# A descriptor scratch of 32 KB per partition for GpSimd, and the room for it

## The chip, the cores and the metric

One NeuronCore of a Trainium2 chip runs the whole program: embedding lookup with three graph summaries, a long convolution, and a mixture of experts. The metric is the device time of one execution in microseconds. It is the median over repeated executions. A profiled execution gives, beside its time, the span from the first to the last instruction and a trace of every instruction and transfer.

## The reference

```python
# token stage: 64 batches of 128 tokens, width 192
emb = word_emb[ids] + pos_emb
g_j = relu((adj_j @ word_emb[gv_j]).mean(over rows) @ W_j.T + b_j)        # three graphs j, 16 wide each
h = layernorm(concat(emb, g_1, g_2, g_3) @ W_proj.T + b_proj) * gamma + beta
# convolution over the 128 positions, filter k made by a small sine network
h = h + fft_conv(layernorm(h), k) + bias * layernorm(h)
# experts: 8192 tokens, 8 experts, 2 of them for each token, hidden width 768
x = layernorm(h); top2, w = top_k(x @ Wr.T), softmax
h = h + sum_k w_k * (gelu(x @ Wi[e_k].T + bi) @ Wo[e_k].T + bo)
```

## The kernel before

The program is written by hand: five engine programs, each in a fixed order, that meet only through semaphores. No planner places waits, and two buffers that share memory are not ordered by anything but the semaphores in the text.

**The first stage** takes 16 tiles (NQ) of four batches each. GpSimd looks rows of the embedding table up with indirect transfers of 128 rows: four for the tokens (`emb_g`, L499) and twelve for the three graphs (`ev_g`, L507) in each tile, 256 in all. It holds itself back by waits on the landing of earlier ones (`emb_in`, `ev_in`), so that at most twelve are outstanding. VectorE sums the rows of the graphs' matrices (`row_sums`, L1093 and L1095). TensorE turns the tokens' rows around, applies the column means to the looked-up rows (L615, L616) and projects (L632, L633). ScalarE copies what TensorE turned into `xt0` and `xt1`. VectorE adds the position into `ys` (L1064) and normalizes it into `Hs` (L1072, L1075). Beside it the experts' weights are split into two bf16 halves: ScalarE makes the high half and VectorE the low one (`split_lo`, L1086 and L1087), one expert for every two tiles. VectorE's preparation before all this (from L965 on) copies constants, `iota_f` among them (L968), and clears buffers.

**The convolution** follows, 24 chunks of eight channels with the filter laid out as matrices; VectorE adds each chunk into `Hs` and gathers the statistics of the next normalization in `hstats` (L1130).

**The routing** scores every token, takes two experts (`best`, `pick`, `oh`), counts and ranks (`ohb`, `cum`), and makes the lists of rows to fetch and to add (`id_g`, `id_s`), all with small VectorE instructions, ScalarE's exponentials (`wsm`) and a few matmuls on one-hot matrices.

**The experts** take 71 tiles (NT) of 256 rows. For each tile GpSimd fetches two times 128 rows (`fetch`, L539) and adds two times 128 finished rows to the output by scatters that accumulate (`add_rows`, L548). The scatters of a tile wait for those of the tile before to land. TensorE multiplies up (L766 to L770) and down (L785 to L787).

[...]

In the kernel before every buffer of the first stage and of the routing has a place of its own:

```python
xt0 = sb("xt0", [128, 2, Q * 128])
xt1 = sb("xt1", [128, 2, Q * 128])
ys = sb("ys", [128, 2, Q, D])
...
hstats = sb("hstats", [128, B, XR, 6])
...
nc = bacc.Bacc("TRN2", target_bir_lowering=False, num_devices=1)
```

Of the kernel before, what the change touches and what calls it, by code (L numbers as in the profile page):

```python
# [6 lines left out]
B, S, D = 64, 128, 192  # L7
V = 30522
GRAPHS, GD = 3, 16
E, F = 8, 768  # L10
# [3 lines left out]
Q = 4  # L14
# [9 lines left out]
NC = NT * TS // 128  # L24
# [7 lines left out]
XR = D // D1  # L32
# [3 lines left out]
HALF = B // 2  # L36
# [6 lines left out]
TG = 16  # L43
TB = B // TG
# [12 lines left out]
def tower(nc, t, out):  # L57
    fp32, bf16, i32, u32 = mybir.dt.float32, mybir.dt.bfloat16, mybir.dt.int32, mybir.dt.uint32
    ALU, ACT, AX = mybir.AluOpType, mybir.ActivationFunctionType, mybir.AxisListType
    ctx = ExitStack()  # L60
    with ctx:
        def sb(name, shape, dt=fp32):
            return ctx.enter_context(nc.sbuf_tensor(name, shape, dt))
# [4 lines left out]
        def repeat(ap, at, n):  # L68

            dims = [list(d) for d in ap.ap]  # L70
            dims.insert(at, [0, n])
            return bass.AP(tensor=ap.tensor, offset=ap.offset, ap=dims)
# [38 lines left out]
        tri = sb("tri", [128, 128], bf16)  # L111
        ones_b = sb("ones_b", [128, 128], bf16)
        zero_f = sb("zero_f", [128, 2, D])
        iota_f = sb("iota_f", [128, 256])
        iota_r = sb("iota_r", [128, NC, 2], bf16)

        cst = sb("cst", [128, 128 + 128 + 256 + 128 + 1 + NC + 2 * TG])
# [25 lines left out]
        adj_s = sb("adj_s", [128, 2, GRAPHS, Q, 128])  # L143
        gt_s = sb("gt_s", [128, 2, KG])

        xt0 = sb("xt0", [128, 2, Q * 128])
        xt1 = sb("xt1", [128, 2, Q * 128])
        ys = sb("ys", [128, 2, Q, D])

        stats = sb("stats", [128, GRP, 6])  # L150
        mv = sb("mv", [128, GRP, 2])
# [26 lines left out]

        xnT = old_adj[:, 0:2 * 6 * 128].rearrange("p (a c n) -> p a c n", a=2, c=6)

        hstats = sb("hstats", [128, B, XR, 6])
        hmv = sb("hmv", [128, B, 2])
        seed = sb("seed", [128, 3, B])
        rev_e = sb("rev_e", [128, E])
        best = sb("best", [128, 4, HALF])
        pick = sb("pick", [128, 2, HALF, E])
        wsm = sb("wsm", [128, 4, B])

        rt = ev_g[:, :, :, :, :].rearrange("p a g q d -> p (a g q d)")
        toep = rt[:, 0:RING * CC * 128].rearrange("p (a c t) -> p a c t", a=RING, c=CC)  # L190
# [2 lines left out]
        def carve(n):  # L193
            at[0] += n
            assert at[0] <= 2 * GRAPHS * Q * D
            return rt[:, at[0] - n:at[0]]
# [5 lines left out]

        oh = carve(2 * E * B).rearrange("p (k b e) -> p k b e", k=2, e=E)
        sl = carve(E * B).rearrange("p (b e) -> p b e", e=E)
        ohb = sb("ohb", [128, E * B], bf16)
        cum = sb("cum", [128, E * B], bf16)

        def of_group(room, g):
            first, n = GROUPS[g]
# [3 lines left out]

        slot = carve(2 * B)
        sloti = carve(3 * 2 * B).bitcast(i32).rearrange("p (a k b) -> p a k b", a=3, k=2)
        slq = sb("slq", [128, TG, 2, TB], bf16)
        slp = sb("slp", [128, TG, 2, TB], bf16)
        cnti = sb("cnti", [128, 2, E], i32)

        row_k = sb("row_k", [128, NC])  # L220
        row_o = carve(NC)
        id_f = carve(NC)
        id_g = sb("id_g", [128, NC], i32)
        id_s = sb("id_s", [128, NC], i32)

        eidr = carve(1)
        eid = sb("eid", [1, NT], i32)
# [731 lines left out]
        def _(dve):  # L959
            v = nc.vector  # L960
# [4 lines left out]
            v.tensor_copy(ident[:, :], cst[:, 0:128])  # L965
            v.tensor_copy(identb[:, :], cst[:, 0:128])
            v.tensor_scalar(tri[:, :], cst[:, 128:256], -1.0, None, ALU.add)
            v.tensor_copy(iota_f[:, :], cst[:, 256:512])  # L968
            v.tensor_copy(iota_r[:, :, :], repeat(cst[:, 256:256 + NC], 2, 2))
            v.memset(ones_b[:, :], 1.0)  # L970
            v.memset(zero_f[:, :, :], 0.0)
# [53 lines left out]
            for h in range(2):  # L1025
                e = slice(h * E, (h + 1) * E)
# [109 lines left out]
            for c in range(per, NCH):  # L1136
                add_conv(c // RING, c % RING)
                fence()
                r, k = c // per - 1, c % per
# [257 lines left out]
```

How the kernel before makes its waits and increments, by code:

```python
        def after(eng, semaphore, value):  # L81
            if not isinstance(value, int) or value > 0:
                eng.wait_ge(semaphore, value)
# [259 lines left out]
        def store_expert(eng, e):  # L344
            eng.wait_ge(w_lo, e + 1)
            eng.dma_start(blob_d[bass.ds(e, 1), :, :].rearrange("e p x -> p (e x)"), blob[:, :]).then_inc(w_out, 16)
# [1 line left out]
        @block.sync  # L348
# [39 lines left out]
                sp.dma_start(bi, t["bi"][bass.ds(e, 1), :, :].rearrange("e p x -> p (e x)")).then_inc(w_in, 16)  # L388
                sp.dma_start(bo,
                              t["bo"][bass.ds(e, 1), :, :].rearrange("e o x -> o (e x)").to_broadcast([128, D])).then_inc(w_in, 16)
            load_adj(0, 0)
            load_adj(1, 1)
            load_expert(0)
            with sp.Fori(0, NQ // 2 - 1) as it:
                for p in range(2):
                    sp.wait_ge(colsum, 2 * it + p + 1)
                    load_adj(2 * it + p + 2, p)
                sp.wait_ge(w_out, 16 * (it + 1))
                sp.sem_inc(sp_turn, 1)
                load_expert(it + 1)
            sp.wait_ge(kready, 2)
            sp.dma_start(kpad_d[0:D0, :], kT[:, 0, :]).then_inc(kpad_stored, 16)
            sp.dma_start(kpad_d[D0:D, :], kT[0:D1, 1, :]).then_inc(kpad_stored, 16)
            sp.wait_ge(kpad_stored, 32)
# [3 lines left out]
                sp.dma_start(toep[:, s, :, :], src).then_inc(toep_in[s], 16)  # L413
            sp.wait_ge(gvec, NQ)
            for s in range(RING):
# [29 lines left out]
            sp.wait_ge(w_out, 16 * E)
            sp.wait_ge(xrow_out, 16 * NG)
```

## Time and profile before

| | |
|---|---|
| median of 3 runs | 1026.73 us (1025.55 to 1028.08) |
| profiled execution | 1028.28 us, of which the span is 1026.2 us |
| TensorE, busy share of the span | 84% |
| GpSimd, busy share | 67% |
| VectorE, busy share | 62% |
| ScalarE, busy share | 49% |
| GpSimd's queue of transfers | 53.26 MB, 27.4% of the 16 DMA engines' span |
| mean granted TensorE clock | 0.84 of full speed |

PE is TensorE, DVE is VectorE, ACT is ScalarE and POOL is GpSimd. A busy share is an average over the whole span, whose stages have different limits. [...] A line such as L507 is a line of the kernel before. "Issue" in front of an instruction is idle time in which the engine waited for nothing that the profile shows.

### The profile page before, as it was taken

How to read it: one execution, taken by the hardware profiler on the slowest of the kernel's cores; microseconds unless marked ns; L12 is line 12 of the kernel's file. 1: busy time of each engine (PE TensorE's matmuls, PEld its weight loads, DVE VectorE, ACT ScalarE, POOL GpSimd, SP SyncE). 2: the span in 40 equal slices, each digit the busy share in tenths (PEclk: the TensorE clock that was granted, in tenths of full speed). 3: DMA queues.
4: the chain of work that ended last, by engine and by line, in shares of the span. 5: the costliest groups of instructions: out<-in, count | busy, mean ns of one | idle time of the engine just before them, and what ended most of it. 6: DMA issues, size and time to landing. Idle time of an engine off the chain costs nothing.

```text
span 1026.2 us, 21916 instructions
## 1 busy us (share of the span) xinstructions
PE 862.7 (84%) x7384; PEld 817.0 (80%) x7384; DVE 636.3 (62%) x1995; ACT 506.9 (49%) x1200; POOL 682.7 (67%) x600
## 2 busy tenths in 40 slices
PE   3959899888887849980769999899899999999993
PEld 2959889877877839880558999799889989999993
DVE  3267767766766557899835655455556656656662
ACT  1122331232212425686845666566566666666661
POOL 6777777777777200379057888677768878788864
PEclk9956566666566669995589999999999999999997
DMA  7436737647456449726726446834764464444442
GB/s 248 117 116 209 223 106 242 189 138 248 135 189 199 117 120 289 225 90 157 207 53 166 63 61 132 214 55 62 199 140 63 60 171 64 62 59 61 59 45 30
DMA packets 99526, 138.06 MB, mean 135 GB/s; under 512 B 13427, under 2 KB 81174, under 8 KB 97398
## 3 DMA queue, kind: packets, MB, share of 16 engines
q0 software_dynamic: 39552, 53.26, 27.4%
q1 hardware_dynamic: 58886, 73.40, 23.4%
q10 hardware_dynamic: 1008, 10.34, 2.7%
q8 instruction: 49, 0.80, 0.3%
q14 instruction: 31, 0.25, 0.1%
HBM read 98.14 MB, written 38.82 MB: 133 GB/s over the span
## 4 chain that ended last, share of the span: by engine, by line
PE 37%; POOL 25%; DMA 13%; issue 12%; DVE 8%; ACT 3%; DVEq 2%; POOLq 0%; SPq 0%; ACTq 0%
POOL ev_g L507 16%; DMA out<-Hs,id_s 6%; POOL emb_g L499 5%; PE bank L785 5%; PE bank L787 5%; PE bank L786 5%; PE bank L766 4%; PE bank L770 3%; PE bank L769 3%; PE bank L767 3%; PE bank L768 3%; POOL out L548 3%; DMA emb_g<-in_word_emb,ids_i 2%; DMA ev_g<-in_word_emb,ids_i 2%; DVE hstats L1130 2%
## 5 line engine op out<-in xcount | busy, mean ns | idle before, releaser
L950 ACT ACTIVATE Hs<-bank,U 128x256 bf16<-128x256 f32 x426 | 214.1, 503 | 178.0 <-PE bank L770 178.0
L548 POOL DMA_INDIRECT out<-Hs,id_s x142 | 235.8, 1661 | 61.9 <-issue 48.9
L1317 DVE TENSOR_TENSOR Hs<-Hs 128x512 bf16<-128x512 f32 x213 | 147.6, 693 | 175.9 <-ACT Hs L951 159.5
L507 POOL DMA_INDIRECT ev_g<-in_word_emb,ids_i x192 | 189.6, 988 | 66.3 <-issue 56.1
L951 ACT ACTIVATE Hs<-bank,U 128x256 f32<-128x256 f32 x426 | 216.5, 508 | 0.0
L785 PE MATMUL bank<-U,Hs 128*128 128x192 bf16 x852 | 210.0, 247 | 0.3 <-issue 0.3
L787 PE MATMUL bank<-U,Hs 128*128 128x192 bf16 x852 | 208.8, 245 | 0.0
L786 PE MATMUL bank<-U,Hs 128*128 128x192 bf16 x852 | 208.5, 245 | 0.0
L539 POOL DMA_INDIRECT blob<-xtab_d,id_g x142 | 142.2, 1002 | 93.9 <-DVE Hs L1317 36.6
L766 PE MATMUL bank<-blob,U 128*128 128x256 bf16 x426 | 117.0, 275 | 16.5 <-issue 14.1
L767 PE MATMUL bank<-blob,U 128*128 128x256 bf16 x426 | 116.9, 274 | 0.0
L770 PE MATMUL bank<-blob,U 128*128 128x256 bf16 x426 | 116.9, 274 | 0.0
L769 PE MATMUL bank<-blob,U 128*128 128x256 bf16 x426 | 116.9, 274 | 0.0
L768 PE MATMUL bank<-blob,U 128*128 128x256 bf16 x426 | 116.8, 274 | 0.0
L615 PE MATMUL bank<-cs,ev_g 128*128 128x1 f32 x384 | 91.3, 307 | 12.4 <-DMA ev_g<-in_word_emb,ids_i 12.4
L615 PEld LDWEIGHTS bank<-cs,ev_g 128*128 128x128 f32 x384 | 83.8, 269 | 13.2 <-DMA ev_g<-in_word_emb,ids_i 13.2
L616 PE MATMUL bank<-cs,ev_g 128*128 128x1 f32 x384 | 92.2, 309 | 0.0
L616 PEld LDWEIGHTS bank<-cs,ev_g 128*128 128x128 f32 x384 | 85.3, 274 | 0.0
L786 PEld LDWEIGHTS bank<-U,Hs 128*128 128x128 bf16 x852 | 83.6, 98 | 0.0
L785 PEld LDWEIGHTS bank<-U,Hs 128*128 128x128 bf16 x852 | 82.8, 97 | 0.5 <-issue 0.5
L787 PEld LDWEIGHTS bank<-U,Hs 128*128 128x128 bf16 x852 | 82.6, 97 | 0.0
L499 POOL DMA_INDIRECT emb_g<-in_word_emb,ids_i x64 | 63.9, 998 | 23.3 <-issue 18.9
(213 smaller groups left out, 1600.8 us busy)
## 6 DMA issues: line engine op xcount, KB each, us to landing
adj_s<-in_adj SPq DMA_DIRECT2D x48, 256.0 KB, 8.0
ev_g<-kpad_d SPq DMA_DIRECT2D x24, 512.0 KB, 5.9
U<-blob_d SPq DMA_DIRECT2D x14, 771.0 KB, 5.0
wst<-in_wsrc SPq DMA_DIRECT2D x8, 1344.0 KB
blob_d<-blob ACTq DMA_DIRECT2D x7, 1443.0 KB
U<-blob_d SPq DMA_DIRECT2D x14, 672.0 KB
xtab_d<-U SPq DMA_DIRECT2D x4, 1552.0 KB, 13.2
out<-Hs SPq DMA_DIRECT2D x4, 1536.0 KB, 12.8
```

The source lines that it names most:

```text
L507: pool.indirect_dma_start(ev_g[:, p, j, b, :], None, t["word_emb"], bass.IndirectOffsetOnAxis(ap=ids_i[:, 1 + j, i * Q + b:i * Q + b + 1], ...
L548: pool.indirect_dma_start(out, bass.IndirectOffsetOnAxis(ap=id_s[:, 2 * q + h:2 * q + h + 1], axis=0), yo[:, q % RX, h, :], None, compute_ ...
L615: mm(bank[3][:, k:k + 1], ev_g[:, p, j, b, 0:D0], cs[:, p, k:k + 1], start=True, stop=True)
L616: last = mm(bank[3][:, 16 + k:17 + k], ev_g[:, p, j, b, D - 128:D], cs[:, p, k:k + 1], start=True, stop=True)
L766: mm(ps, hi[:, a], x0, start=True, stop=False)
L767: mm(ps, hi[:, a], x2, start=False, stop=False)
L769: mm(ps, hi[:, r], x1, start=False, stop=False)
L785: mm(ps, hh[w][:, f, n], hi[:, c], start=f == 0, stop=False)
L786: mm(ps, hh[w][:, f, n], lo[:, c], start=False, stop=False)
L787: last = mm(ps, hl[w][:, f, n], hi[:, c], start=False, stop=f == FC - 1)
L950: f(hh[w][:, d, :], ps, ACT.Gelu, bias=bi[:, d:d + 1])
L951: last = f(hf[w][:, d, :], ps, ACT.Gelu, bias=bi[:, d:d + 1])
```

## The change

The scratch is set to 32768 bytes of each partition. To make room, `xt0`, `xt1` and `ys` become slices of one tensor `room`, and eleven buffers of the later stages (`hstats`, `hmv`, `seed`, `best`, `pick`, `wsm`, `ohb`, `cum`, `slq`, `slp`, `row_k`) and the two lists `id_g` and `id_s` are cut out of the same tensor from its start. `iota_f`, which nothing reads, goes, and with it its copy on VectorE. Shapes, steps, semaphores and the order of all other instructions stay.

```diff
-        iota_f = sb("iota_f", [128, 256])
...
-        xt0 = sb("xt0", [128, 2, Q * 128])
-        xt1 = sb("xt1", [128, 2, Q * 128])
-        ys = sb("ys", [128, 2, Q, D])
+        room = sb("room", [128, 2 * 2 * Q * 128 + 2 * Q * D])
+        xt0 = room[:, 0:2 * Q * 128].rearrange("p (a n) -> p a n", a=2)
+        xt1 = room[:, 2 * Q * 128:4 * Q * 128].rearrange("p (a n) -> p a n", a=2)
+        ys = room[:, 4 * Q * 128:].rearrange("p (a q d) -> p a q d", a=2, q=Q)
+        at_r = [0]
+
+        def carve_r(n):
+            at_r[0] += n
+            assert at_r[0] <= 4 * Q * 128 + 2 * Q * D
+            return room[:, at_r[0] - n:at_r[0]]
...
-        hstats = sb("hstats", [128, B, XR, 6])
-        hmv = sb("hmv", [128, B, 2])
-        seed = sb("seed", [128, 3, B])
+        hstats = carve_r(B * XR * 6).rearrange("p (b r x) -> p b r x", b=B, r=XR)
+        hmv = carve_r(B * 2).rearrange("p (b x) -> p b x", b=B)
+        seed = carve_r(3 * B).rearrange("p (k b) -> p k b", k=3)
...
-        ohb = sb("ohb", [128, E * B], bf16)
-        cum = sb("cum", [128, E * B], bf16)
+        ohb = carve_r(E * B // 2).bitcast(bf16)
+        cum = carve_r(E * B // 2).bitcast(bf16)
...
-        id_g = sb("id_g", [128, NC], i32)
-        id_s = sb("id_s", [128, NC], i32)
+        id_g = carve_r(NC).bitcast(i32)
+        id_s = carve_r(NC).bitcast(i32)
...
-            v.tensor_copy(iota_f[:, :], cst[:, 256:512])
...
-    nc = bacc.Bacc("TRN2", target_bir_lowering=False, num_devices=1)
+    nc = bacc.Bacc("TRN2", target_bir_lowering=False, num_devices=1, dynamic_dma_scratch_size=32768)
```

## Rows read from the trace of the kernel before

**Rows 1.** Busy us (instructions) by stretch: PE, PEld, DVE, ACT, POOL; then PEclk, DMA, GB/s.
```profile
0.00:349.00 349.00, 281.32 (x1432) 272.47 (x1432) 223.22 (x884) 87.22 (x175) 253.74 (x260) 0.68 0.56 176
...
516.00:888.00 372.00, 352.18 (x3789) 329.97 (x3790) 209.40 (x472) 238.07 (x636) 280.43 (x214) 0.99 0.52 106
888.00:1026.20 138.20, 121.35 (x1326) 114.84 (x1323) 73.60 (x167) 80.81 (x216) 96.88 (x70) 0.96 0.39 52
```

**Rows 2.** The chain by line: from 3 to 349 us, then from 888 to 1026.
```profile
by line: POOL ev_g L507 46.1%; issue 22.5%; POOL emb_g L499 15.4%; DMA emb_g<-in_word_emb,ids_i 6.6%; DMA ev_g<-in_word_emb,ids_i 6.3%; PE bank L615 1.6%; PE bank L616 1.5%; ACT gt_s L832 0.1%; POOLq L84 0.0%
...
by line: DMA out<-Hs,id_s 48.1%; POOL out L548 23.5%; issue 14.9%; POOL blob L539 8.1%; POOLq L61 1.3%; POOLq L546 0.3%
```

**Rows 3.** GpSimd's groups, whole span: busy us, mean ns, idle before by releaser.
```profile
L548 POOL DMA_INDIRECT out<-Hs,id_s x142 | 235.8, 1661 | 61.9 <-issue 48.9 <-DMA out<-Hs,id_s 13.0
L507 POOL DMA_INDIRECT ev_g<-in_word_emb,ids_i x192 | 189.6, 988 | 66.3 <-issue 56.1 <-DMA emb_g<-in_word_emb,ids_i 5.4 <-DMA ev_g<-in_word_emb,ids_i 4.2
L539 POOL DMA_INDIRECT blob<-xtab_d,id_g x142 | 142.2, 1002 | 93.9 <-DVE Hs L1317 36.6 <-DVEq L1301 28.6 <-issue 23.5
L499 POOL DMA_INDIRECT emb_g<-in_word_emb,ids_i x64 | 63.9, 998 | 23.3 <-issue 18.9 <-DMA ids_i<-in_ids 2.7 <-DMA ev_g<-in_word_emb,ids_i 1.7
```

**Rows 4.** GpSimd's timeline: start, duration in us, idle before. Gathers 3, 8, 112, 114, 140, 255.
```profile
5.89 0.94 POOL L499 DMA_INDIRECT emb_g<-in_word_emb,ids_i  x1 [0.30 <-issue]
...
12.12 1.02 POOL L507 DMA_INDIRECT ev_g<-in_word_emb,ids_i  x1 [0.30 <-issue]
...
150.71 1.36 POOL L507 DMA_INDIRECT ev_g<-in_word_emb,ids_i  x1 [0.30 <-issue]
...
153.64 1.21 POOL L499 DMA_INDIRECT emb_g<-in_word_emb,ids_i  x1 [0.30 <-issue]
...
188.49 2.17 POOL L507 DMA_INDIRECT ev_g<-in_word_emb,ids_i  x1 [0.30 <-issue]
...
341.36 0.95 POOL L507 DMA_INDIRECT ev_g<-in_word_emb,ids_i  x1 [0.30 <-issue]
```

**Rows 5.** GpSimd alone, the gathers' first and last quarter: busy us (instructions), PEclk, DMA, GB/s.
```profile
3.00:88.00 85.00, 63.61 (x64) 0.81 0.57 177
...
260.00:346.00 86.00, 62.31 (x64) 0.62 0.52 164
```

**Rows 6.** VectorE's timeline: start, duration in us.
```profile
12.04 0.29 DVE L968 COPY iota_f<-cst 128x256 f32<-128x256 f32 x1
12.24 0.30 DVE L969 CAST iota_r<-cst 128x284 bf16<-128x284 f32 x1
...
149.43 1.82 DVE L1086 TENSOR_TENSOR blob<-wst,blob 128x1536 bf16<-128x1536 f32 x1 [2.28 <-ACT blob L850]
...
153.46 0.56 DVE L1095 TENSOR_TENSOR adj_s<-adj_s 128x384 f32<-128x384 f32 x1
...
188.08 1.76 DVE L1086 TENSOR_TENSOR blob<-wst,blob 128x1536 bf16<-128x1536 f32 x1 [2.44 <-ACT blob L850]
```

**Rows 7.** The chain in order of time: start, us, what.
```profile
12.12 6.41 DMA ev_g<-in_word_emb,ids_i
...
356.82 0.34 PE bank L633 x2
...
364.06 0.66 DVE ys L1072 x2
...
394.71 1.11 DVE hstats L1130 x8
```

**Rows 8.** GpSimd's timeline over one tile of the last stretch.
```profile
910.95 1.80 POOL L548 DMA_INDIRECT out<-Hs,id_s  x1 [0.30 <-issue]
913.05 1.59 POOL L548 DMA_INDIRECT out<-Hs,id_s  x1 [0.31 <-issue]
914.94 1.02 POOL L539 DMA_INDIRECT blob<-xtab_d,id_g  x1 [0.30 <-issue]
916.27 0.98 POOL L539 DMA_INDIRECT blob<-xtab_d,id_g  x1 [0.30 <-issue]
```

More of the change, by code:

```diff
@@ L179, in tower @@
         xnT = old_adj[:, 0:2 * 6 * 128].rearrange("p (a c n) -> p a c n", a=2, c=6)
-        hstats = sb("hstats", [128, B, XR, 6])
-        hmv = sb("hmv", [128, B, 2])
-        seed = sb("seed", [128, 3, B])
+        hstats = carve_r(B * XR * 6).rearrange("p (b r x) -> p b r x", b=B, r=XR)
+        hmv = carve_r(B * 2).rearrange("p (b x) -> p b x", b=B)
+        seed = carve_r(3 * B).rearrange("p (k b) -> p k b", k=3)
         rev_e = sb("rev_e", [128, E])
-        best = sb("best", [128, 4, HALF])
-        pick = sb("pick", [128, 2, HALF, E])
-        wsm = sb("wsm", [128, 4, B])
+        best = carve_r(4 * HALF).rearrange("p (k b) -> p k b", k=4)
+        pick = carve_r(2 * HALF * E).rearrange("p (k b e) -> p k b e", k=2, b=HALF)
+        wsm = carve_r(4 * B).rearrange("p (k b) -> p k b", k=4)
         rt = ev_g[:, :, :, :, :].rearrange("p a g q d -> p (a g q d)")
@@ L215, in tower @@
         sloti = carve(3 * 2 * B).bitcast(i32).rearrange("p (a k b) -> p a k b", a=3, k=2)
-        slq = sb("slq", [128, TG, 2, TB], bf16)
-        slp = sb("slp", [128, TG, 2, TB], bf16)
+        slq = carve_r(TG * TB).bitcast(bf16).rearrange("p (g k t) -> p g k t", g=TG, k=2)
+        slp = carve_r(TG * TB).bitcast(bf16).rearrange("p (g k t) -> p g k t", g=TG, k=2)
         cnti = sb("cnti", [128, 2, E], i32)
-        row_k = sb("row_k", [128, NC])
+        row_k = carve_r(NC)
         row_o = carve(NC)
         id_f = carve(NC)
-        id_g = sb("id_g", [128, NC], i32)
-        id_s = sb("id_s", [128, NC], i32)
+        id_g = carve_r(NC).bitcast(i32)
+        id_s = carve_r(NC).bitcast(i32)
         eidr = carve(1)
```

## The prediction

> **What bounds the kernel now.** I read the busy time by stretch first, then the chain of waits in each stretch, then GpSimd's own groups and its timeline. The span is 1026.2 us. By stretch [rows 1], the lookup stage (0 to 349 us) keeps POOL busy for 253.7 of 349.0 us and PE for 281.3, at a granted clock of 0.68, so PE's busy figure there is partly slowness. The chain decides: in that stage 46.1% of it is L507, 15.4% L499, 22.5% "issue", and PE's two graph lines have 1.6 and 1.5% [rows 2]. So stage one ends when GpSimd has issued its 256 gathers. From 516 to 888 us PE is busy for 352.2 of 372.0 us at 0.99 and sets the pace (POOL 280.4). In the last 138 us the chain is scatters and their landings, 48.1% and 23.5% [rows 2]; there GpSimd issues four transfers per 256-row tile back to back.
>
> [...] The four groups [rows 3]: 192 and 64 gathers of 988 and 998 ns mean, 142 fetches of 1002 ns, 142 scatters of 1661 ns. The idle time ahead of stage one's gathers is mostly "issue": 56.1 us ahead of L507 and 18.9 ahead of L499 [rows 3], 0.30 us at a time [rows 4].
>
> **The change part by part.** No wait, semaphore or transfer is added, moved or removed; one VectorE instruction goes.
>
> (a) *A deeper scratch.* It can save only what GpSimd now loses because the scratch is full. Three places could hold that loss: the duration of a gather, the gap ahead of it, and the waits for landings.
>
> Duration and gap: the third gather, when hardly anything has been written, takes 0.94 us with 0.30 idle ahead; the next to last, number 255, takes 0.95 with 0.30 [rows 4]. By quarters of the stage, 64 gathers take 63.61 us and the last 64 take 62.31 [rows 5]. A cost of a filling scratch would be missing at first and then stay; here nothing is missing at first, and the last quarter is the cheapest. All gathers together exceed 256 x 0.947 by 11.1 us (189.6 + 63.9 - 242.4 [rows 3]). That surplus is the upper bound of what a full scratch could cost in this stage. But it sits in about thirty gathers, and I compared their times with VectorE's: number 112 (150.71, 1.36 us) runs under L1086, 114 (153.64, 1.21) under the row sum L1095, 140 (188.49, 2.17) under the next L1086 [rows 4, 6]. L1086 comes once in two tiles, and with it the pattern returns every 30 gathers or so. These are two engines in each other's way, which no scratch mends. The lower bound is zero, and I take zero, since each gather over 1.05 us, the first of all apart, has its VectorE row.
>
> [...]
>
> Landings: GpSimd waits 5.4 + 4.2 + 1.7 = 11.3 us for its own gathers in stage one [rows 3]. The first of them is the landing of gather 8, 6.41 us [rows 7], with only a dozen transfers ever written; so it isn't room that is short there, it is the transfer itself that is late. The kernel itself never lets more than twelve gathers be outstanding, by its waits on emb_in and ev_in, and these stay. Bounds: 0 to 11.3 us, I take 0.
>
> In the fetch and scatter part, one late tile shows a scatter of 1.80 us, the next of 1.59, then two fetches of 1.02 and 0.98, with 0.30 ahead of each [rows 8]: the same fixed gap and no stall for room. Again zero.
>
> (b) *iota_f goes.* L968 runs at 12.04 for 0.29 us and the next starts at 12.24, so VectorE's preparation is 0.20 us shorter [rows 6]. Gather 8, at 12.12, is 1.02 instead of 0.95 us under it [rows 4]: 0.07 us. After it GpSimd waits for a landing anyway (6.41 us), which hides this; without that cover it would be 0.07 us. The row sums behind the preparation come up to 0.20 us earlier, and gathers 13 and 14 run under them. Bounds 0 to 0.3 us; I take 0.2. [...]
>
> (c) *Shared places.* room's first owners are done before its second ones start: the last projection at 356.82 us, the last ys at 364.06, the first hstats row at 394.71 [rows 7]. The writers and readers are ordered by semaphores that were there before, so sharing puts no wait anywhere: zero. Moving tensors changes addresses, not shapes or steps; I know no row that prices an address, and take zero.
>
> Sum: 1028.28 us (the profiled execution: span 1026.2 and 2.1 around it) - 0.2 = 1028.1 us. That execution lies 1.55 us above the median of the runs, so against the median: 1026.73 - 0.2 = 1026.5 us. About 0.3%, or 3.1 us, is what a measurement of this kernel can tell from no change.
>
> **The rivals.**
>
> *The scratch was full after all (faster).* Then the surplus of 11.1 us, the landing waits of 11.3 us, or both, fall. The smaller of them wholly gone gives 1026.7 - 11.1 = 1015.6 us; half of it 1021. For it: stage one and the last stretch are bound by GpSimd. Against it: the flat quarters, and the VectorE rows. 7 in 100.
>
> *A deeper scratch costs GpSimd more per transfer (slower).* If its program does work in proportion to the transfers that it still holds, a ring twice as deep holds more, and each issue grows. The place: 256 gathers of stage one and some 70 transfers of the last stretch [rows 1], 326 on the chain. It decides from 3.1 us / 326 = 9.5 ns each; with 20 ns it gives 1026.7 + 6.5 = 1033 us. In the middle PE's slack would hide most of it. [...] 6 in 100.
>
> *The collisions fall otherwise.* VectorE's start moves by 0.2 us against GpSimd's. The seven gathers under L1086 pay between 0.41 (number 112) and 1.22 us (number 140) over 0.95 [rows 4]; if all went from one end to the other that is 7 x 0.81 = 5.7 us, and from the present mixture about half, 2.9 us either way, 1023.6 to 1029.4. The landing waits can pass some of that on or swallow it. Over 0.3% each way: 3 in 100 faster, 4 slower.
>
> *The setting does nothing.* The ring keeps its depth and only the reserved room grows. The time is the same as in my forecast, so it shares its chance.
>
> **How the numbers follow.** No measurable change, with or without an effect of the setting: 0.80; faster 0.10 (7 + 3); slower 0.10 (6 + 4). The prediction is the likeliest case, 1026.5 us. Its own range is the spread of the runs before, 1025.5 to 1028.1, widened by the collisions to 1023.6 and 1029.4. The range for 8 times in 10 takes in the runs' spread on top of the collisions, 1.2 below and 1.4 above: 1022.4 to 1030.8, rounded to 1022.5 and 1030.8; it leaves out most of the two GpSimd rivals.
>
> **What the profile of the changed kernel would show.** Right: gathers of 0.94 to 0.95 us with 0.30 us ahead, long ones still under L1086 and L1095, L507 and L499 means within 1% of 988 and 998 ns; stage one ending at 349 us within 2; scatters of 1.6 to 1.8 us; no L968; hstats still first touched some 30 us after the last ys. Wrong on the scratch: gathers under L1086 that are no longer long, or landing waits well below 11.3 us, with stage one ending before 345 us. Wrong the other way: the shortest gather over 0.96 us or the gap over 0.31, or growth from the first quarter to the last. Wrong on the sharing: a wait of VectorE or ACT ahead of hstats, pick or wsm that isn't there now. What would make the prediction wrong is above all a loss that the first gathers already pay, for which the rows before show no contrast.

## The result and the profile after: 0.6% slower

The changed kernel takes 1033.27 us (median of 42 runs, 1028.4 to 1041.5), the kernel before on the same chip 1026.9 us (42 runs). The ratio is 1.006 with a 95% interval of 1.0045 to 1.0074: 0.6% slower, some 6.4 us. The predicted 1026.5 us and the range up to 1030.8 both miss it. The profiled execution took 1033.1 us with a span of 1030.9, against 1028.28 and 1026.2 before; so the two traces show 4.8 us of the loss. Lines of GpSimd, TensorE and ScalarE now stand six further down, those of VectorE five.

By stretch (columns as in [rows 1]), the changed kernel:

```profile
0.00:349.00 349.00, 285.81 (x1430) 276.76 (x1431) 221.66 (x878) 87.09 (x173) 253.24 (x260) 0.67 0.57 176
516.00:888.00 372.00, 352.65 (x3789) 330.29 (x3790) 208.33 (x473) 238.19 (x636) 277.56 (x212) 0.98 0.51 105
888.00:1030.90 142.90, 121.27 (x1325) 114.77 (x1322) 73.72 (x167) 80.81 (x216) 101.94 (x73) 0.94 0.39 52
```

TensorE is busy as long in every stretch, to within 2% (285.8, 352.7 and 121.3 us against 281.3, 352.2 and 121.4). Only GpSimd's numbers move: 212 of its instructions instead of 214 lie between 516 and 888 us, and 73 instead of 70 come after. It has fallen behind. Its groups (columns as in [rows 3]):

```profile
L554 POOL DMA_INDIRECT out<-Hs,room x142 | 236.7, 1667 | 73.1 <-issue 69.2 <-DMA out<-Hs,room 2.4 <-DVE Hs L1335 1.5
L513 POOL DMA_INDIRECT ev_g<-in_word_emb,ids_i x192 | 189.8, 988 | 67.4 <-issue 56.1 <-DMA emb_g<-in_word_emb,ids_i 6.0 <-DMA ev_g<-in_word_emb,ids_i 4.7
L545 POOL DMA_INDIRECT blob<-xtab_d,room x142 | 142.8, 1006 | 87.4 <-issue 33.8 <-DVEq L1306 29.7 <-DVE Hs L1322 23.3
L505 POOL DMA_INDIRECT emb_g<-in_word_emb,ids_i x64 | 63.2, 988 | 23.4 <-issue 18.3 <-DMA ids_i<-in_ids 2.7 <-DMA ev_g<-in_word_emb,ids_i 2.4
```

Against [rows 3], no group's mean grew by more than 6 ns (988 and 988 ns for the gathers, 1006 for a fetch, 1667 for a scatter). What grew is the idle time ahead of the scatters, 73.1 instead of 61.9 us, and within it "issue": time in which GpSimd waited for nothing that the profile shows, 69.2 instead of 48.9. Part of these 20 us is a change of label only: waits for a landing that the view put under "DMA out" before (13.0 us, now 2.4) stand under "issue" now. Idle time ahead of the fetches shrank, from 93.9 to 87.4 us.

The new idle time can be found. GpSimd's timeline (start, duration, what, idle before) around the first scatter of tile 29, the kernel before:

```profile
736.73 1.02 POOL L539 DMA_INDIRECT blob<-xtab_d,id_g  x1 [0.98 <-DVE Hs L1317]
738.06 0.98 POOL L539 DMA_INDIRECT blob<-xtab_d,id_g  x1 [0.30 <-issue]
739.34 1.63 POOL L548 DMA_INDIRECT out<-Hs,id_s  x1 [0.30 <-issue]
```

and the changed kernel, with VectorE's scaling of the rows that this scatter adds (L1335, from VectorE's timeline) ahead of it:

```profile
738.58 0.65 DVE L1335 TENSOR_SCALAR Hs<-Hs,wk 128x192 f32<-128x192 f32 x2
...
737.92 1.02 POOL L545 DMA_INDIRECT blob<-xtab_d,room  x1 [0.30 <-DVE Hs L1322]
739.25 0.98 POOL L545 DMA_INDIRECT blob<-xtab_d,room  x1 [0.30 <-issue]
743.16 1.62 POOL L554 DMA_INDIRECT out<-Hs,room  x1 [2.93 <-issue]
```

The rows are ready at 739.23, the scatters of the tile before have landed by 739.6 (their landing events in the trace), the fetch ends at 740.23: all that this scatter may wait for is there. It starts 2.93 us later, where 0.30 is usual. The same happens once more, at the first scatter of tile 58; of the kernel before, the same place is shown first:

```profile
936.02 0.98 POOL L539 DMA_INDIRECT blob<-xtab_d,id_g  x1 [0.30 <-DMA out<-Hs,id_s]
937.31 1.80 POOL L548 DMA_INDIRECT out<-Hs,id_s  x1 [0.30 <-issue]
```

```profile
940.62 0.98 POOL L545 DMA_INDIRECT blob<-xtab_d,room  x1 [0.30 <-issue]
944.54 1.62 POOL L554 DMA_INDIRECT out<-Hs,room  x1 [2.94 <-issue]
```

A third, of 0.88 us beyond the usual gap, stands at tile 15 (transfer 329 of GpSimd's 540). About 0.1 of it belongs to a landing: a scatter that waits for the landing of the pair before usually starts 0.74 to 0.78 us after it. I call the idle time that neither the usual gap nor any wait in the program explains a **stall**: here 0.8, 2.63 and 2.64 us. The kernel before has one too, of 0.8 us, at the first scatter of tile 66 (transfer 531), where 0.74 us behind the landing are usual and 1.54 pass; the scatter of the next tile is shown behind it:

```profile
992.06 1.57 POOL L548 DMA_INDIRECT out<-Hs,id_s  x1 [3.55 <-issue]
...
998.17 1.56 POOL L548 DMA_INDIRECT out<-Hs,id_s  x1 [2.68 <-DMA out<-Hs,id_s]
```

Then the **lag**: the start of a tile's first scatter less the end of VectorE's scaling of that tile. Before, it is 1.3 us in most tiles up to 50 and 3.1 at tile 69. In the changed kernel the stall at tile 15 is made up by tile 17, and the lag is 1.3 at tile 28. It is 3.9 at 29, moves between 4.7 and 9.2 up to tile 43, stands at 6.6 from 44 to 57, and is 9.2 at 58 and at 69. It never comes back to 1.3. The end, before (VectorE's last scaling and GpSimd's last pair of scatters):

```profile
1010.40 0.55 DVE L1330 TENSOR_SCALAR Hs<-Hs,wk 128x192 f32<-128x192 f32 x2
...
1017.06 1.55 POOL L548 DMA_INDIRECT out<-Hs,id_s  x1 [2.77 <-issue]
```

and after:

```profile
1010.32 0.55 DVE L1335 TENSOR_SCALAR Hs<-Hs,wk 128x192 f32<-128x192 f32 x2
...
1022.96 1.55 POOL L554 DMA_INDIRECT out<-Hs,room  x1 [2.70 <-issue]
```

The last rows are finished at the same time, 1010.95 and 1010.87. The last pair of scatters starts 6.1 us later before, 12.1 us later after. These 5.9 us are the loss; the last landing gave 1.2 of them back (9.1 us from there to the end of the span before, 7.9 after).

That the three stalls add up to about as much is chance. From the first scatter of tile 0 to that of tile 70 GpSimd takes 480.3 us before and 485.1 after, 4.8 more. The stalls make 5.3 us of the difference (6.04 against 0.76), longer instructions 1.4, and the other idle time ahead of scatters 5.9, mostly waits for landings at tiles 30, 31, 41 and 42 (7.3 us in these four against 1.2 before). Against that, 7.8 us of the idle time ahead of fetches, which was mostly waiting for VectorE, were used up. So a GpSimd that is behind waits less for VectorE, and in this kernel it waits more for its own landings.

### The profile page after: what moved, and what is told of

Same layout as the page of the kernel before. It is cut to its first block and busy times, and to the rows that moved or that the text cites. A ratio compares the mean times of both kernels' runs of the same rounds, so it can differ in the third digit from the quotient of the medians.

```text
span 1030.9 us, 21915 instructions
## 1 busy us (share of the span) xinstructions
PE 867.5 (84%) x7384; PEld 821.4 (80%) x7384; DVE 635.8 (62%) x1994; ACT 506.8 (49%) x1200; POOL 683.1 (66%) x600
## 3 DMA queue, kind: packets, MB, share of 16 engines
q10 hardware_dynamic: 1008, 10.34, 2.7%
## 5 line engine op out<-in xcount | busy, mean ns | idle before, releaser
L554 POOL DMA_INDIRECT out<-Hs,room x142 | 236.7, 1667 | 73.1 <-issue 69.2
L793 PE MATMUL bank<-U,Hs 128*128 128x192 bf16 x852 | 208.8, 245 | 0.0
L545 POOL DMA_INDIRECT blob<-xtab_d,room x142 | 142.8, 1006 | 87.4 <-issue 33.8
L772 PE MATMUL bank<-blob,U 128*128 128x256 bf16 x426 | 117.1, 275 | 15.2 <-issue 13.1
L793 PEld LDWEIGHTS bank<-U,Hs 128*128 128x128 bf16 x852 | 82.6, 97 | 0.0
```

What stands on the lines that cost most here:

```text
L545: pool.indirect_dma_start(xg_f[:, q % RX, h, :], None, xtab_d, bass.IndirectOffsetOnAxis(ap=id_g[:, 2 * q + h:2 * q + h + 1], axis=0)).the ...
L554: pool.indirect_dma_start(out, bass.IndirectOffsetOnAxis(ap=id_s[:, 2 * q + h:2 * q + h + 1], axis=0), yo[:, q % RX, h, :], None, compute_ ...
L772: mm(ps, hi[:, a], x0, start=True, stop=False)
L793: last = mm(ps, hl[w][:, f, n], hi[:, c], start=False, stop=f == FC - 1)
```

## The experiments

All timed runs are against the kernel before, run beside them on the same chip. The changed kernel with another depth differs from it in that one number.

### Depth, sharing or addresses

Three theories: the depth of the scratch (theory 1), the sharing of places with its new order of addresses (theory 2), the addresses behind the larger scratch (theory 3). The expectations take the scratch for a ring that transfers are written into, and that comes round; so did the prediction, with its full scratch and its ring that holds more. That is my assumption: no run shows what stands in the scratch, only what the setting does to the times. A depth of 16 KB names the kernels that leave `dynamic_dma_scratch_size` out. First the changed kernel with the old depth:

```diff
-    nc = bacc.Bacc("TRN2", target_bir_lowering=False, num_devices=1, dynamic_dma_scratch_size=32768)
+    nc = bacc.Bacc("TRN2", target_bir_lowering=False, num_devices=1)
```

> The changed kernel with the scratch back at 16 KB; places stay shared and iota_f stays away. Theory 1 (the depth of the scratch makes GpSimd lose time, most of all in the expert stage, where it can't catch up): the ratio to the kernel before is 0.998 to 1.002, about 1027 us, and the two stalls of 2.6 us that GpSimd shows ahead of transfers 385 and 501 of the changed kernel are gone. Theory 2 (sharing and the missing VectorE instruction shift the engines against each other): still slower by about 0.6%, 1033 us, since all of that is still there. Theory 3 (addresses): about 1027 us as in theory 1, because the tensors move back by 16 KB.

The same, with an unused tensor in front, so that every other buffer lies where the changed kernel has it:

```diff
+        sb("pad", [128, 4096])
```

> As the run before, but with an unused tensor of 16 KB per partition allocated ahead of all others, so that every tensor has the address of the changed kernel while the scratch is 16 KB. Theory 1 (depth): 1027 us, ratio 0.998 to 1.002. Theory 2 (sharing, order): 1033 us. Theory 3 (addresses of the tensors): 1033 us, ratio 1.004 to 1.008; this run and the one without the unused tensor then differ by 6 us.

The changed kernel as it is:

> The changed kernel once more, unchanged, beside the others on the same chip, with another profile. All theories: ratio 1.004 to 1.008. Theory 1 adds that GpSimd's stalls that no wait explains stand ahead of the same transfers, 385 and 501, with 2.6 us each, since the descriptors written up to there are the same in every execution; if they stand elsewhere or are missing while the time is the same, theory 1 loses its mechanism.

And 24 KB (`dynamic_dma_scratch_size=24576`):

> The changed kernel with a scratch of 24 KB. Theory 1 (depth): if what is lost grows with the depth, between 1027 and 1033 us, and the stalls move to other transfers, as a ring of another length comes round elsewhere. Theory 2: 1033 us. Theory 3: any value, as the addresses are those of neither kernel.

Measured, beside a kernel before of 1028.26 us: 16 KB 1028.43 us, ratio 1.0003 (0.9976 to 1.0031); 16 KB behind the unused tensor 1.0025 (0.9999 to 1.0050); 32 KB again 1.0059 (1.0025 to 1.0092); 24 KB 1.0018 (0.9996 to 1.0040). First scatters of tiles 29 and 58 at 16 KB:

```profile
737.76 1.63 POOL L554 DMA_INDIRECT out<-Hs,room  x1 [0.30 <-issue]
...
935.06 1.78 POOL L554 DMA_INDIRECT out<-Hs,room  x1 [0.30 <-issue]
```

at 32 KB again:

```profile
743.49 1.62 POOL L554 DMA_INDIRECT out<-Hs,room  x1 [2.88 <-issue]
...
944.01 1.62 POOL L554 DMA_INDIRECT out<-Hs,room  x1 [2.88 <-issue]
```

and at 24 KB:

```profile
738.27 1.62 POOL L554 DMA_INDIRECT out<-Hs,room  x1 [1.55 <-issue]
...
939.46 1.62 POOL L554 DMA_INDIRECT out<-Hs,room  x1 [1.59 <-issue]
```

With the sharing and without the depth, nothing is lost: theory 2 falls. Theory 3 falls as the whole cause; up to 0.5% for the addresses isn't excluded by that interval, but the trace of that run has neither long stall and the old lag (6.1 us at the last tile). The depth makes the stalls, here always in the same two places. That they would move at 24 KB was wrong; they halved, from 2.6 to 1.3 us. At 24 KB the lag of the last tile is 10.6 us all the same, as landing waits at tiles 30 to 42 came on top, and the time isn't clear of the kernel before.

### How the stall grows with the depth

20 and 28 KB, one execution each:

> The changed kernel with 20 KB of scratch. The long stalls so far: none at 16 KB, 1.25 and 1.29 us at 24 KB, 2.58 to 2.65 at 32 KB, on the first scatters of tiles 29 and 58. If they are work in proportion to the depth beyond 16 KB (0.16 us per KB): 0.6 to 0.7 us at 20 KB, in the same places. If they are waits for the landing of an earlier transfer, which the depth picks: in steps, so 0 or 1.25 us.

> The same with 28 KB. In proportion to the depth beyond 16 KB: 1.9 to 2.0 us on the first scatters of tiles 29 and 58. A wait for a landing, in steps: 1.25 or 2.6 us.

At 20 KB:

```profile
746.91 1.62 POOL L554 DMA_INDIRECT out<-Hs,room  x1 [2.30 <-issue]
...
940.12 1.62 POOL L554 DMA_INDIRECT out<-Hs,room  x1 [1.51 <-issue]
```

At 28 KB:

```profile
743.53 1.62 POOL L554 DMA_INDIRECT out<-Hs,room  x1 [2.64 <-issue]
...
947.42 1.62 POOL L554 DMA_INDIRECT out<-Hs,room  x1 [2.98 <-issue]
```

Of the 2.30 us at 20 KB, 0.57 belong to the landing of the scatters before. The stalls are then 1.4 and 1.2 us at 20 KB, 1.25 and 1.3 at 24, 2.3 and 2.7 at 28, 2.6 and 2.6 at 32: two steps rather than a line, with one trace each for 20, 24 and 28 KB. The times were 1028.55 and 1035.84 us, beside 1029.28 of the kernel before. In the 20 KB run landing waits had brought the lag to 7.9 us at tile 28, ahead of the first long stall, so its lag doesn't measure the stalls.

Smaller depths, first the kernel before with 8 KB (`dynamic_dma_scratch_size=8192`, nothing shared), then the changed one with 8 KB, then the kernel before with 4 KB:

> The kernel before with 8 KB of scratch in place of 16, nothing shared. Theory 1 as it stands (the stall grows with depth, from nothing at 16 KB to 1.3 us at 24 and 2.6 at 32): no stall at 385 or 501, and the time equals the kernel before, 1026.5 to 1029, ratio 1.000 within 0.002; perhaps 1 us better, if the 0.8 us stall at transfer 531 goes too. Rival (a ring must hold what is outstanding, and half of it is too small): new waits between GpSimd's gathers in stage one, gaps above 0.30 us that no semaphore explains, and a time above 1031.

> The changed kernel with 8 KB of scratch: sharing and the missing copy stay, only the depth is halved against before. No long stall; time as the kernel before with 8 KB, 1022 to 1028 us. If 8 KB is itself worth something (the 0.9971 of that run, whose interval touches 1), the ratio is 0.997 again; if that was chance, 0.999 to 1.002.

> The kernel before with 4 KB of scratch. At 8 KB the ratios were 0.9971 and 0.9975, with intervals that just touch 1. If less depth goes on helping: 0.995 or below. If 8 and 16 KB differ by chance: 0.997 to 1.002. If a ring of this size is too small for what is outstanding: new gaps above 0.30 us between stage one's gathers, and 1.002 or more.

| kernel | depth | ratio (95%) | longest stall ahead of a scatter | lag of the last tile |
|---|---|---|---|---|
| before's layout | 4 KB | 1.0001 (0.9979 to 1.0023) | under 0.4 us | 6.1 us |
| before's layout | 8 KB | 0.9971 (0.9943 to 1.0000) | 0.5 | 6.1 |
| shared | 8 KB | 0.9975 (0.9952 to 0.9999) | 0.5 | 4.6 |
| before | 16 KB | 1 | 0.8 (transfer 531) | 6.1 |
| shared | 16 KB | 1.0003 (0.9976 to 1.0031) | 0.8 (transfer 531) | 6.1 |
| shared | 24 KB | 1.0018 (0.9996 to 1.0040) | 1.3, twice | 10.6 |
| shared | 32 KB | 1.0059 (1.0025 to 1.0092) | 2.6, twice | 10.7 |

At 4 KB four of stage one's gathers have 0.36 to 0.41 us ahead of them instead of 0.30 that no wait explains, 0.4 us in all; longer ones, by which a scratch too small was to show, didn't appear. In this table the longest stall grows at every doubling. But at 8 KB there are more of them: 0.3 to 0.5 us ahead of transfers 313, 357, 401, 489 and 533 in both kernels, 44 or 88 transfers apart. Two of them (tiles 11 and 22, before's layout):

```profile
612.12 1.62 POOL L548 DMA_INDIRECT out<-Hs,id_s  x1 [0.71 <-issue]
...
689.38 1.87 POOL L548 DMA_INDIRECT out<-Hs,id_s  x1 [0.77 <-issue]
```

They sum to 2.1 to 2.2 us a kernel, against 0.8 at 16 KB and 5.8 to 6.0 at 32, and GpSimd makes them up. Two kernels with 8 KB come out 0.3% below the kernel before, with intervals that end at 1; 4 KB doesn't go on, so whether 8 KB gains anything stays open.

### Why a stall of 2.6 us is kept to the end

TensorE's six transposes of a tile done twice, to give GpSimd time per tile, at 32 KB and at 16:

```diff
-                for h in range(2):
+                for h in (0, 1, 0, 1):
                     for c in range(3):
                         last = nc.tensor.transpose(xT_ps[:, c * TS + h * 128:c * TS + h * 128 + 128],
```

> The changed kernel (32 KB) with TensorE's six transposes of each tile done twice, which makes each of the 71 tiles some 0.4 to 0.5 us longer and gives GpSimd that much slack per tile. Theory 1 (isolated stalls that are kept only because GpSimd's four transfers take as long as TensorE's tile): the stalls are still there, at transfers 385 and 501, but the lag behind VectorE's finished rows is back at its floor of 1.3 us some ten tiles later, and the time is within 2 us of the 16 KB kernel with the same slack (about 1060). Rival (a deeper ring costs GpSimd time on every transfer, or its stages elsewhere): this kernel is still 5 to 6 us slower than its 16 KB partner.

> The same double transposes with 16 KB of scratch, the partner of the run before: 1027 + 71 x 0.4 to 0.5 = about 1055 to 1062 us by every theory, no stall at transfers 385 and 501, lag at 1.3 us. What counts is its distance to the 32 KB run: under 2 us by theory 1, 5 to 6 us by the rival.

1050.02 us (ratio 1.0228, 1.0189 to 1.0267) and 1046.16 us (1.0199, 1.0158 to 1.0241). The slack came out smaller than meant: (1046.16 - 1026.31) / 71 = 0.28 us per tile. At 32 KB GpSimd's fetches grew as well, as the group of the expert stage shows:

```profile
L545 POOL DMA_INDIRECT blob<-xtab_d,room x142 | 152.8, 1076 | 91.5 <-issue 33.5 <-DVEq L1306 29.7 <-DVE Hs L1322 28.3
```

1076 ns instead of 1008 in the partner. The lag fell from 7.7 us at tile 60 to 5.0 at 69, not to its floor, and the two intervals overlap: undecided.

So the slack was given to GpSimd itself, by leaving out the second scatter of every fourth tile (these rows aren't added to the output), with the counts of the waits on `scat[1]` lowered to match:

```diff
-                for h in range(2):
+                for h in range(1 if q % 4 == 3 else 2):
                     pool.indirect_dma_start(out, bass.IndirectOffsetOnAxis(ap=id_s[:, 2 * q + h:2 * q + h + 1], axis=0), yo[:, q % RX, h, :], None,
```

> The changed kernel (32 KB) which leaves out the second scatter of every fourth tile (17 of 142, so these rows aren't added). GpSimd's four tiles take 1.9 us less, about 0.5 us of slack per tile. Where: if the scatters are counted, the 59th is now the first of tile 33 and the 117th the first of tile 66, and there the long stalls sit, 2.6 us each; if a place or a moment counts, they stay on tiles 29 and 58. What they cost: if they reach the end only for want of slack, the lag is back under 2 us some six tiles after each stall, and the distance to the 16 KB partner is under 1.5 us if the second stall comes early enough (tile 58), or up to 3 us where it sits on tile 66. Rival (the depth costs time elsewhere too): 5 to 6 us as before.

> The partner with 16 KB, with the same 17 scatters left out: no long stall; by every theory 2 to 5 us under the kernel before, as the lag of the last ten tiles (3 us, and 6 at the last) goes too: 1022 to 1025 us.

1020.56 us at 32 KB (ratio 0.9932, 0.9912 to 0.9953) and 1023.91 at 16 KB (0.9961, 0.9940 to 0.9983): the 5 to 6 us between the depths are gone. The long stall is still there at 32 KB, on tile 62 (neither on 66, where a count of scatters would put it, nor on 58), and here is GpSimd's last pair:

```profile
958.96 0.98 POOL L545 DMA_INDIRECT blob<-xtab_d,room  x1 [0.30 <-issue]
962.95 1.63 POOL L555 DMA_INDIRECT out<-Hs,room  x1 [3.01 <-issue]
...
1011.58 1.56 POOL L555 DMA_INDIRECT out<-Hs,room  x1 [2.72 <-DMA out<-Hs,room]
```

The lag is 4.0 us at tile 62 and 1.8 at 64; at the last tile it is 3.5 in both kernels. The other stall sat where GpSimd waits anyway: over transfers 384 to 387 its idle time is 6.78 us at 32 KB and 6.32 at 16. So a stall costs what GpSimd can't make up. The rival, a cost elsewhere, is refuted.

### What is counted up to a stall

40 more gathers in the pause behind stage one (rows thrown away):

```diff
+            after(pool, emb_t, NQ)
+            for k in range(40):
+                if k % 8 == 0 and k > 0:
+                    pool.wait_ge(more_in, 16 * k)
+                pool.indirect_dma_start(emb_g[:, k // Q % 2, k % Q, :], None, t["word_emb"],
+                                        bass.IndirectOffsetOnAxis(ap=ids_i[:, 0, k:k + 1], axis=0)).then_inc(more_in, 16)
+            pool.wait_ge(more_in, 16 * 40)
```

> The changed kernel with 40 more gathers issued by GpSimd in the pause after stage one (their rows are thrown away). Theory 1 (the lost time belongs to a count of transfers written into the ring): the two long stalls stay at transfers 385 and 501 of all, which are now the first scatters of tiles 19 and 48 in place of 29 and 58, each about 2.6 us; the short one, at 329, falls on tile 5. Rival (the stalls belong to a place in the program or to a moment of the expert stage): they stay on the first scatters of tiles 15, 29 and 58, now transfers 369, 425 and 541. Time by either: no more than 10 us from the changed kernel's 1033, if the 40 gathers fit into the pause.

Transfers 329 and 385 of all (tiles 5 and 19), then the first scatters of tiles 29 and 58:

```profile
580.48 1.85 POOL L563 DMA_INDIRECT out<-Hs,room  x1 [0.77 <-issue]
...
684.09 1.62 POOL L563 DMA_INDIRECT out<-Hs,room  x1 [1.17 <-issue]
...
756.96 2.06 POOL L563 DMA_INDIRECT out<-Hs,room  x1 [3.60 <-issue]
...
958.60 1.62 POOL L563 DMA_INDIRECT out<-Hs,room  x1 [2.92 <-issue]
```

Both theories got half: the short stalls went with the count of all transfers, the long ones stayed with the tiles. These are transfers 129 and 245 counted from the stage's first fetch. The time, 1045.9 us, was also past the 1043 allowed; the lag ended at 13.6 us.

Then eight more gathers directly ahead of the first fetch, eight more of the fetches' own kind there, and eight gathers inside the stage, one in each of GpSimd's rounds 10 to 17 (one execution each; the form is that of the diff above):

> The changed kernel (32 KB) with eight more gathers ahead of the first fetch, after the pause (their rows are thrown away). In the run with 40 more gathers ahead of the pause the long stalls stayed with tiles 29 and 58, which are transfers 129 and 245 after the pause. Theory 1b (the count of transfers since the pause): the stalls come two tiles earlier, on the first scatters of tiles 27 and 56, 2.6 us each. Rival (the scatters alone are counted, or a moment or place of the expert stage): they stay on tiles 29 and 58. Time by either 1033 + 10, for the eight gathers.

> The changed kernel (32 KB) with eight more transfers ahead of the first fetch, after the pause, this time of the same kind as the fetches (rows of the same intermediate table, thrown away). If fetches and scatters count and lookups of the word table do not: the long stalls come two tiles earlier, on the first scatters of tiles 27 and 56, 2.6 us each. If only what follows the first fetch of the stage counts, or a place of the stage: they stay on tiles 29 and 58. Time about 1033 + 14 for the eight transfers, by either.

> The changed kernel with eight more gathers from the word table inside the stage, one in each of GpSimd's rounds 10 to 17 (thrown away). If lookups of the word table don't count: the stalls stay on tiles 29 and 58. If everything after the first fetch counts: tiles 27 and 56. Time 1033 and up to 10 us more, as GpSimd has no slack to take them in.

With eight ahead, of either kind, the long stalls stayed on tiles 29 and 58 (2.8 and 2.7 us in both runs). With eight inside, they are ahead of the first scatters of tiles 27 (1.8 us) and 47 (2.6), and tile 58 has none:

```profile
741.70 1.90 POOL L555 DMA_INDIRECT out<-Hs,room  x1 [2.11 <-issue]
...
881.69 1.62 POOL L555 DMA_INDIRECT out<-Hs,room  x1 [2.91 <-issue]
...
954.78 1.63 POOL L555 DMA_INDIRECT out<-Hs,room  x1 [0.30 <-issue]
```

So the first long stall stood on the 129th transfer from the stage's first fetch in every kernel of 20 KB or more but the one with scatters left out, where it was mostly hidden; the inner eight count, those ahead don't. The second came 116 transfers after it, but 80 after it with the inner eight, and on the 246th with 17 scatters left out. No rule that I tried gives all of these: what is counted, and what GpSimd's program does in the 2.6 us, stay open. (These runs took 1050.43, 1050.16 and 1047.22 us; the 14 to 17 us over the changed kernel's 1033 are more than the eight transfers alone and more than expected, and why stays open.)

Two explanations of the 2.6 us can be held against the traces. Of a loading of program code nothing shows: of the 80 packets of the two queues that carry instructions, none starts inside either stall of the changed kernel (739.6 to 743.2 us and 941.6 to 944.6). A wait for the last packet of GpSimd's queue should end about equally long behind it each time, as the waits for a landing at tiles 67 to 70 of the kernel before do (1.06 to 1.08 us behind that packet, 0.74 behind the landing), and the stalls don't. But for the one of 1.8 us above, the long stalls at 32 KB last 2.3 to 2.8 us, while the scatter starts 0.58 us behind that packet (tile 29 with 40 more gathers), 1.5 us (both stalls of the changed kernel) or 3.45 us (tile 29 with eight gathers ahead). Against the landing of the pair before it stands still: 3.60 to 3.62 us behind it in 13 of the 15 long stalls at 32 KB (2.76 at tile 27 with the inner eight, 4.52 at tile 29 with double transposes), some 2.8 us more than the 0.74 to 0.78 that such a wait usually takes. What fills these 2.8 us isn't shown.

## Why the prediction was wrong

**The step that failed is the first term of part (a).** It began with "It can save only what GpSimd now loses because the scratch is full", and asked of each place (duration, gap, landings) what a deeper scratch could give back. For "the fetch and scatter part" it took "Again zero" from one late tile [rows 8]. That zero was right as a gain: no run was better for depth. It was never bounded as a loss, though the trace of before can't show what a depth costs that it doesn't have. A hint was there: tile 66, later than the one that was read, has a stall of 0.8 us before the change. Measured: stalls of 2.6 us each at tiles 29 and 58 that 16 KB doesn't have, and the last scatters start 5.9 us later. The signs that the prediction named look at gathers, at the length of scatters and at stage one; none looks at the gap ahead of a scatter.

**The rival for a deeper scratch** had the sign and, at 20 ns, by luck the time of 1033 us, but not the form. It put the cost on every transfer of stage one and of the last stretch. Gathers stayed at 988 ns, with the last at 0.95 us and 0.30 ahead:

```profile
343.30 0.95 POOL L513 DMA_INDIRECT ev_g<-in_word_emb,ids_i  x1 [0.30 <-issue]
```

Two transfers of 540 started it. And "in the middle PE's slack would hide most of it" was wrong by [rows 8], which I had: 1.80 + 1.59 + 1.02 + 0.98 and four gaps of 0.30 are 6.59 us per tile, with no gap left to give. In the changed kernel the lag stays at 6.6 us from tile 44 to 57 while GpSimd runs without a pause but its gaps of 0.30: it does a tile in 6.59 us, TensorE in 6.58 to 6.60 (from one tile's last L793 to the next's), and VectorE's scalings come 6.59 us apart too. A loss there is kept to the end, though TensorE is the busier engine by far. Slack there was only where a tile took longer: before, the scalings of tiles 16 to 19 come 7.3 to 10.4 us apart, and GpSimd sits idle ahead of its fetches. The stall of tile 15 was made up there; from tile 45 to 69 no tile takes over 7.0 us.

**Landings and stage one** held: no group of gathers became longer there, the last gather starts at 343.30 instead of 342.6, and the landing waits are 6.0 + 4.7 + 2.4 = 13.1 us against 11.3. From 8 KB up no step shows a gain from more depth, and the 0.3% between 4 KB (1.0001) and 8 KB (0.9971) is within the intervals.

**Part (b)**, 0.2 us from the missing copy, can't be seen in the time (1.0003 with sharing and without the copy). Its reading was weak too: I put gather 8's 1.02 us down to L968. The copy is gone, and gather 8 takes 1.04, under the cast that follows (both from the timelines of the changed kernel):

```profile
12.05 0.30 DVE L974 CAST iota_r<-cst 128x284 bf16<-128x284 f32 x1
...
12.12 1.04 POOL L513 DMA_INDIRECT ev_g<-in_word_emb,ids_i  x1 [0.30 <-issue]
```

In this trace, without the copy, the gather is no shorter (1.04 against 1.02 us). As the cast runs beside it in both kernels, the rows can't say what the copy alone cost.

**Part (c)**, sharing at no cost, held: 1.0003 with an interval of 0.3% to either side, and 1.0025 with the changed kernel's addresses, where the interval leaves up to 0.5%. The collisions between VectorE and GpSimd didn't fall otherwise in stage one: all gathers together take 253.0 us against 253.5. "The setting does nothing" is refuted.

## What to carry to other kernels

Bound a resource's change from both sides: here the trace showed no wait for room, and more room gained nothing (1.0018 at 24 KB, 1.0059 at 32), but it wasn't free. An engine with a low busy share (GpSimd, 67%) whose cycle per tile equals that of the bounding engine (6.59 us for both) has no slack in that tile: add its gaps to its instructions before you call a loss hidden, and follow its lag from tile to tile, since here what was lost was kept until tiles in which the other engine took longer (7.3 to 10.4 us at tiles 16 to 19), and what was lost at tile 58 to the end. A scratch larger than 16 KB gained nothing, 32 KB cost 0.6%, and 4 and 8 KB did no harm (1.0001 and 0.9971).

## What the runs showed of the hardware

- A larger scratch for GpSimd's transfers brings rare stalls that no semaphore explains, 1.2 to 1.4 us each at 20 and 24 KB and 2.3 to 2.8 (once 1.8) at 28 and 32, ahead of first scatters of a tile in the expert stage; at 16 KB the longest is 0.8 (1.1 with the 17 scatters left out), at 8 KB 0.5, with one at every 44th or 88th transfer, at 4 KB none above 0.4.
- The first long one comes with the 129th transfer from the stage's first fetch (transfer 385 of the changed kernel; also with 40 or 8 more gathers ahead), but for the run with 17 scatters left out; among stage one's 256 gathers the gaps above 0.4 us stand at the waits for landings alone, at 32 KB as at 16.
- A scatter that waits for the landing of the pair before usually starts 0.74 to 0.78 us after it; behind a long stall at 32 KB it starts 3.60 to 3.62 us after it, in 13 of 15.
- Which transfers count, and what GpSimd's program does in that time, the runs don't tell. No packet of a queue that carries instructions starts inside either stall of the changed kernel (0 of 80), and the scatter starts 0.58 to 3.45 us behind the last packet of GpSimd's queue.
